# A conditional layer and expert MLP on one core: weight loads on GpSimd that wait for step events, and a reordered first phase

## The chip, the cores and the metric

One core of one Trainium2 chip runs the whole program. The time is the device time of one execution in microseconds (us), as the median of several runs. Engines are named as in the profile: PE (TensorE), PEld (its weight load), DVE (VectorE), ACT (ScalarE), POOL (GpSimd) and SP (SyncE).

## The reference

Input `x` is 32 samples of 128 tokens by 512 values. Two residual layers follow each other:

```python
# layer 0: shared weights and 8 rank-16 pieces, mixed by cond[b, e]
out  = einsum('btc,oc->bto', x, W_base) + b_base
h    = einsum('btc,erc->bter', x, As)
x    = x + out + 2.0 * einsum('bter,eor,be->bto', h, Bs, cond)
# layer 1: one expert of 8 for each sample, expert = argmax(cond[b])
up     = x @ W_up[expert].T + b_up[expert]
gate   = x @ W_gate[expert].T + b_gate[expert]
hidden = silu(up) * gate
x      = x + hidden @ W_down[expert].T + b_down[expert]
```

All in float32. The kernel splits each operand into a high part and a low part and makes each product with three matmuls: high by high, high by low, low by high.

## The kernel before, in words

**Phase 1: eight groups of four samples (layer 0).** In a group PE does 20 products for `x` (for each of four blocks `k` of the input: one for the rank part, `low_ps`, and four for the base part, `base_ps[m]`), then four products that bring the rank part back, which need `low_hi` and `low_lo`. These are 72 matmuls of 128x512. ACT makes `x_hi` of the next group, block by block, as soon as PE has used the block (`x_used`), then `low_hi`; DVE makes `x_lo`, scales the rank part (`low`), makes `low_lo`, adds the base result to `xg` and turns it (`turn`) for a copy in token order. `xg` has three buffers, `x_hi` and `x_lo` one each. SP stores the turned copy (`nat_scratch`, four DMAs), loads `x` of the group three ahead once ACT's store of `x1` from that buffer has landed, and loads chunks of the first expert's weights into a ring of four. ACT and DVE split two chunks in each of the groups 1 to 6.

After group 0 DVE computes `table`: the 32 samples sorted by expert, a word for each sample (does a run of equal experts begin here, before, after), the expert of each run and the number of runs. Readers of `table` wait for `table_ready`.

**Phase 2: 32 steps of one sample (layer 1), in sorted order.** Step `s` on PE is four quarters (up, gate, up, gate: 48 matmuls into `q_ps`) and then the down product of sample `s-2` (24 matmuls): 72 matmuls. With this input the runs begin at the steps 0, 5, 9, 15, 21, 23, 25 and 30. A run's weights are 12 chunks of 512 KB: 0 to 4 ("early") are split one step before the run begins, 5 to 7 ("mid") in its first step, 8 to 11 (the down weights) two steps after the start, and each goes to the place of the old run's chunk when PE has used that.

What orders the work in a step, engine by engine (all queues are strictly in order):

- DVE: mid chunks if a run begins; `seed_down(s-2)`, which puts residual and down bias into a PSUM bank and waits for `resid_loaded` and for `bias_down_loaded` of the run of sample `s-2` (L765 to L772); `hidden_low(s-2)`; `gated(s, 0)`; `turn_hidden(s, 0)`; down chunks, early chunks 0 and 1; `x1_low(s+1)`; `gated(s, 1)`; `turn_hidden(s, 1)`; early chunks 2 to 4.
- PE waits, ahead of the down product, for `d_seeded`, for `hid_lo_ready`, and for DVE's signal on each down chunk (given also when there is nothing to split, L837).
- SP: output store, `load_hidden(s-1)` (four DMAs of 128 KB, behind `hidden_low(s-2)` and the store of the hidden tile), load of `x1` for `s+2`, `load_resid(s-1)`, store of the hidden tile.
- POOL: for each run `r` from 1 on: up and gate bias and chunks 0 to 7 of run `r+1`, then chunks 8 to 11 and last the down bias of run `r` itself. It begins as soon as DVE has split the early chunks of run `r`, at the end of the step before `r` begins.

## Time and profile before

| | |
|---|---|
| median of 3 runs | 702.15 us (701.76 to 703.12) |
| the profiled execution | 703.93 us |
| its span in the trace | 702.2 us |
| matmuls | 2889, of them 9 to warm up |
| busy, share of the span | PE 96%, PEld 78%, DVE 52%, ACT 42%, POOL 8% |
| DMA | 146.49 MB, mean 209 GB/s |

The profile is of one execution, 1.8 us longer than the median of the others and 1.7 us longer than its own span. PE is busy nearly all the time, so the time is the number of matmuls times their pace plus what PE waits and what it runs at the lower clock. What matters is where PE stands idle and what ended each wait.

### The profile page before, as it was taken

How to read it: one execution, taken by the hardware profiler on the slowest of the kernel's cores; microseconds unless marked ns; L12 is line 12 of the kernel's file. 1: busy time of each engine (PE TensorE's matmuls, PEld its weight loads, DVE VectorE, ACT ScalarE, POOL GpSimd, SP SyncE). 2: the span in 40 equal slices, each digit the busy share in tenths (PEclk: the TensorE clock that was granted, in tenths of full speed). 3: DMA queues.
4: the chain of work that ended last, by engine and by line, in shares of the span. 5: the costliest groups of instructions: out<-in, count | busy, mean ns of one | idle time of the engine just before them, and what ended most of it. 6: DMA issues, size and time to landing. Idle time of an engine off the chain costs nothing.

```text
span 702.2 us, 11431 instructions
## 1 busy us (share of the span) xinstructions
PE 671.2 (96%) x2889; PEld 547.8 (78%) x2889; DVE 364.6 (52%) x495; ACT 297.9 (42%) x432; POOL 54.0 (8%) x109
## 2 busy tenths in 40 slices
PE   8997999998899999999999999999998989999987
PEld 5875888876688878887888878888876877888865
DVE  5848676543236435634633725436547474536533
ACT  4123223313236445725434625335456573535522
POOL 0000000002000300120000300000403031100000
PEclk9998999999999999999999999999998999999999
DMA  8198788548733983397343595333888879653241
GB/s 270 61 346 264 250 254 255 143 128 308 201 141 105 346 296 119 140 373 257 111 128 111 218 364 164 105 130 109 315 297 320 306 286 333 206 207 105 91 131 48
DMA packets 78276, 146.49 MB, mean 209 GB/s; under 512 B 7090, under 2 KB 42931, under 8 KB 76339
## 3 DMA queue, kind: packets, MB, share of 16 engines
q1 hardware_dynamic: 59184, 83.12, 37.2%
q0 software_dynamic: 13888, 54.53, 21.2%
q10 hardware_dynamic: 5186, 8.67, 3.5%
q14 instruction: 15, 0.11, 0.0%
q8 instruction: 3, 0.05, 0.0%
HBM read 104.35 MB, written 41.94 MB: 208 GB/s over the span
## 4 chain that ended last, share of the span: by engine, by line
PE 60%; DMA 16%; DVE 9%; issue 6%; SPq 5%; ACT 2%; DVEq 2%; ACTq 0%
PE bank L899 20%; PE bank L900 20%; PE bank L901 20%; DMA row<-nat_scratch 11%; DVE w_lo L675 3%; DVE hid_split L795 2%; DMA xg<-x_t 2%; DMA late<-hid_scratch 2%; SPq L285 2%; SPq L234 1%; DMA hid_scratch<-late 1%; SPq L206 1%; DVE early L781 1%; DVE xg L739 1%; ACT w_hi L511 1%
## 5 line engine op out<-in xcount | busy, mean ns | idle before, releaser
L899 PE MATMUL bank<-w_hi,x_split 128*128 128x512 f32 x520 | 202.6, 390 | 3.8 <-DVE x_split L675 3.8
L901 PE MATMUL bank<-w_hi,x_split 128*128 128x512 f32 x520 | 202.3, 389 | 0.0
L900 PE MATMUL bank<-w_lo,x_split 128*128 128x512 f32 x520 | 202.3, 389 | 0.0
L463 ACT ACTIVATE bank<-bias 128x512 f32 (+1 forms) x128 | 76.4, 598 | 111.5 <-DVE early L781 98.9
L899 PEld LDWEIGHTS bank<-w_hi,x_split 128*128 128x128 f32 x520 | 97.6, 188 | 25.4 <-DVE x_split L675 3.8
L899 PE MATMUL bank<-w_hi,hid_split 128*128 128x512 f32 x248 | 100.3, 404 | 16.0 <-DVE w_lo L675 8.9
L901 PEld LDWEIGHTS bank<-w_hi,x_split 128*128 128x128 f32 x520 | 97.6, 188 | 20.3
L900 PEld LDWEIGHTS bank<-w_lo,x_split 128*128 128x128 f32 x520 | 97.6, 188 | 20.1
L900 PE MATMUL bank<-w_lo,hid_split 128*128 128x512 f32 x248 | 99.0, 399 | 0.0
L901 PE MATMUL bank<-w_hi,hid_split 128*128 128x512 f32 x248 | 98.5, 397 | 0.0
L769 DVE TENSOR_TENSOR bank<-row,bias 128x512 f32<-128x512 f32 x32 | 22.4, 700 | 127.4 <-DMA row<-nat_scratch 88.9
L479 ACT ACTIVATE hid_split<-late 128x1024 fp32r<-128x1024 f32 x31 | 32.9, 1062 | 131.0 <-PE bank L901 79.2
L781 DVE TENSOR_TENSOR early<-bank,early 128x512 f32<-128x512 f32 x64 | 43.9, 687 | 74.6 <-PE bank L901 73.5
L675 DVE TENSOR_TENSOR w_lo<-raw,w_hi 128x1024 fp32r<-128x1024 f32 x54 | 63.2, 1211 | 22.0 <-ACT w_hi L511 20.0
L899 PEld LDWEIGHTS bank<-w_hi,hid_split 128*128 128x128 f32 x248 | 47.9, 193 | 29.7 <-issue 7.3
L899 PE MATMUL bank<-x_hi,l_hi 128*128 128x512 f32 x160 | 63.1, 395 | 0.9 <-DVE x_lo L675 0.9
L900 PE MATMUL bank<-x_lo,l_hi 128*128 128x512 f32 x160 | 63.0, 394 | 0.0
L901 PE MATMUL bank<-x_hi,l_lo 128*128 128x512 f32 x160 | 62.9, 393 | 0.0
L901 PEld LDWEIGHTS bank<-w_hi,hid_split 128*128 128x128 f32 x248 | 48.1, 194 | 10.4
L493 ACT ACTIVATE early<-bank 128x512 f32<-128x512 f32 x64 | 37.8, 590 | 43.1 <-PE bank L901 43.1
L900 PEld LDWEIGHTS bank<-w_lo,hid_split 128*128 128x128 f32 x248 | 48.2, 194 | 9.8
L398 ACT ACTIVATE x_hi<-xg 128x512 fp32r<-128x512 f32 x32 | 19.9, 630 | 77.6 <-PE bank L901 60.1
(89 smaller groups left out, 599.7 us busy)
## 6 DMA issues: line engine op xcount, KB each, us to landing
raw<-l_w POOLq DMA_DIRECT2D x42, 512.0 KB, 8.6
raw_late<-l_w POOLq DMA_DIRECT2D x42, 512.0 KB, 12.3
hid_scratch<-late SPq DMA_DIRECT2D x32, 512.0 KB, 2.8
late<-hid_scratch SPq DMA_DIRECT2D x124, 128.0 KB, 2.9
nat_scratch<-turned SPq DMA_DIRECT2D x32, 256.0 KB, 4.5
bias<-l_b POOLq DMA_DIRECT2D x8, 1024.0 KB, 5.4
row<-nat_scratch SPq DMA_DIRECT2D x32, 256.0 KB, 3.0
out<-row SPq DMA_DIRECT2D x32, 256.0 KB, 2.1
```

The costliest lines, as they stand in the source:

```text
L285: sp.dma_start(into[j * QUAD:(j + 1) * QUAD, :].rearrange("b (i m) -> b i m", i=NQ), quads[j]).then_inc(hid_loaded, 16)
L398: nc.scalar.activation(xk(x_hi, k), xk(xg[n], k), ACT.Copy).then_inc(x_hi_ready, 1)
L463: nc.scalar.activation(q_ps[q][:, :], bias[:, bass.ds((run % 2) * BIAS + q * N, N)], ACT.Copy).then_inc(q_seeded, 1)
L479: nc.scalar.activation(hid_hi[:, :].rearrange("p (k i a) -> p i k a", k=KH, i=NQ), hid_t[:, :].rearrange("p (i k a) -> p i k a", k=KH, i=N ...
L493: nc.scalar.activation(act_up[:, :], q_ps[2 * half][:, :], ACT.Silu).then_inc(silu_ready, 1)
L675: return nc.vector.tensor_tensor(lo, whole, hi.bitcast(F32), ALU.subtract)
L769: nc.vector.tensor_tensor(d_ps[n][:, :].rearrange("t (k i a) -> t k i a", k=KD, i=NQ), resid[:, :].rearrange("t (i k a) -> t k i a", k=KD, ...
L781: nc.vector.tensor_tensor(hidden[half][:, :], q_ps[2 * half + 1][:, :], act_up[:, :], ALU.mult).then_inc(h_ready, 1)
L795: nc.vector.tensor_tensor(hid_lo[:, :].rearrange(by_quad, k=KH, i=NQ), hid_t[:, :].rearrange("p (i k a) -> p i k a", k=KH, i=NQ), hid_hi[: ...
L899: nc.tensor.matmul(dst, still_hi, moving_hi, start=first and not onto, stop=False, skip_group_check=onto)
L900: nc.tensor.matmul(dst, still_hi, moving_lo, start=False, stop=False, skip_group_check=onto)
L901: return nc.tensor.matmul(dst, still_lo, moving_hi, start=False, stop=last, skip_group_check=onto)
```

## The change

Five things change.

1. **POOL waits for steps.** `table` gets a row `T_START`: the first sample of each run. In iteration `r` POOL waits, before the loads for run `r+1`, until the hidden tile of sample `start-1` has been loaded (in step `start`), and before the down chunks of run `r` until that of sample `start` has been (in step `start+1`). Ahead of the loop, run 1's early chunks go first, the bias after them, and the mid chunks wait for the first hidden load. The first bias loads wait for three turned groups in place of one. Behind the sort, DVE has four more small instructions for the row.
2. **First chunks two per group.** SP issues chunks `2g` and `2g+1` behind the loads of group `g`; before, it issued chunks 0 to 3 ahead of everything and the others a group earlier.
3. **Rank product first.** From group 1 on PE does the four rank products of a group before the 16 base products. ACT makes `low_hi` after the first block of the next `x_hi` and not after the third; DVE makes one block of `x_lo` ahead of `low_lo` and three behind it.
4. **Last group and step 0.** The split `x1` of even samples lies in a free `xg` buffer, so ACT and DVE split sample 0 early in group 7. The load of `x1` for sample 1 is issued by ACT in step 0, behind `silu(0, 0)`, and not by SP.
5. `WARM` goes from 9 to 11.

```diff
@@ constants
-WARM = 9
+WARM = 11
@@ gpsimd
-            pool.wait_ge(turn_done, GS)
+            pool.wait_ge(turn_done, 3 * GS)
...
                 pool.wait_ge(raw_early_free, EARLY)
-                pool.wait_ge(raw_mid_free, MID)
...
+                for c in range(EARLY):
+                    load_chunk(expert, c)
                 load_bias(expert, BIAS)
-                for c in range(UG):
+                pool.wait_ge(raw_mid_free, MID)
+                pool.wait_ge(hid_loaded, 16 * NQ)
+                for c in range(EARLY, UG):
                     load_chunk(expert, c)
             with pool.Fori(1, E) as r:
                 with pool.If(runs > r):
+                    start = pool.value_load(table[0:1, bass.ds(r + T_START, 1)], min_val=1, max_val=B)
                     with pool.If(runs > r + 1):
                         expert = entry(pool, T_EXPERT, r + 1, E - 1)
-                        wait_converted(EARLY - 1, r)
+                        pool.wait_ge(hid_loaded, start * 16 * NQ)
                         pool.wait_ge(bias_loaded, r * 16 + 16)
                         load_bias(expert, ((r + 1) % 2) * BIAS)
                         for c in range(UG):
                             wait_converted(c, r)
                             load_chunk(expert, c)
                     expert = entry(pool, T_EXPERT, r, E - 1)
+                    pool.wait_ge(hid_loaded, start * 16 * NQ + 16 * NQ)
                     for c in range(UG, CHUNKS):
@@ sync
-            for c in range(FIRST_RING):
-                load_chunk(first, c)
...
-                for c in range(2 * g + 2, 2 * g + 4):
-                    if FIRST_RING <= c < CHUNKS:
+                for c in range(2 * g, min(2 * g + 2, CHUNKS)):
+                    if c >= FIRST_RING:
                         wait_converted(c - FIRST_RING)
-                        load_chunk(first, c)
+                    load_chunk(first, c)
...
-            load_x1(1, 1)
@@ scalar
-                for k in range(KD - 1):
+                for k in range(KD):
                     if k == 0:
                         act.wait_ge(x_loaded[(n + 1) % XB], loaded)
                     next_x_high(g + 1, (n + 1) % XB, k)
-                low_high(g)
-                next_x_high(g + 1, (n + 1) % XB, KD - 1)
+                    if k == (KD - 2 if g == 0 else 0):
+                        low_high(g)
...
+                if start == 0:
+                    for m, stores in enumerate((3, 4, 2)):
+                        act.wait_ge(x1_stored[m], 16 * stores)
+                    sample = entry(act, T_SAMPLE, 1, B - 1)
+                    act.dma_start(x1[1][:, :], x1_dram[bass.ds(sample, 1)].rearrange("a p n -> p (a n)")).then_inc(x1_loaded[1], 16)
...
+            act.wait_ge(x1_stored[0], 16 * 3)
+            act.wait_ge(turn_done, (G - 1) * GS)
+            x1_high(0, 0, used=False)
             act.wait_ge(x1_made, (G - 1) * KD + 1)
             seed(0, 3, 0)
-            act.wait_ge(x_used, G * KD)
-            x1_high(0, 0, used=False)
@@ tensor
+                if not first:
+                    pe.wait_ge(low_scaled, g)
+                    for k in range(KD):
+                        pe.wait_ge(x_lo_ready, g * KD + (k + 1))
+                        low_part(k)
```

On SP, behind `table_ready`, the turned copy of group 0 and the load of `x` for group 3 stood behind four chunk loads (`raw` is the ring). Before:

```order
L206 TENSOR_LOAD table [waits table_ready]
L206 ISA x2
L220 ISA
L220 DMA raw<-l_w 128x1024
...
L220 DMA raw<-l_w 128x1024
L234 DMA nat_scratch<-turned 32x16x128 [waits turn_done]
L234 DMA nat_scratch<-turned 32x16x128 x3
L228 DMA xg_60<-x_t 128x2048 [waits turn_done,x1_stored0]
L234 DMA nat_scratch<-turned 32x16x128 [waits turn_done]
```

With the change:

```order
L209 TENSOR_LOAD table [waits table_ready]
L209 ISA x2
L237 DMA nat_scratch<-turned 32x16x128 [waits turn_done]
L237 DMA nat_scratch<-turned 32x16x128 x3
L231 DMA xg_60<-x_t 128x2048 [waits turn_done,x1_stored0]
L223 ISA
L223 DMA raw<-l_w 128x1024
...
L237 DMA nat_scratch<-turned 32x16x128 [waits turn_done]
```

The turned copy and the `x` load are now first, and two chunk loads follow them in place of four ahead.

On ACT in group 1 (`xg_62` is the `x` of group 2) the split of the rank result stood behind three blocks of `x_hi`. Before:

```order
L398 ACTIVATE x_hi<-xg_62 128x4x128 [waits x_used,x_loaded2]
L398 ACTIVATE x_hi<-xg_62 128x4x128 [waits x_used] x2
L417 ACTIVATE low_hi<-low 128x512 [waits low_scaled]
L398 ACTIVATE x_hi<-xg_62 128x4x128 [waits x_used]
L412 ACTIVATE w_hi<-raw 128x1024 [waits ring_loaded0]
L412 ACTIVATE w_hi<-raw 128x1024 [waits ring_loaded1]
L423 DMA x_scratch<-xg_61 128x4x512 [waits x1_made]
```

With the change:

```order
L403 ACTIVATE x_hi<-xg_62 128x4x128 [waits x_used,x_loaded2]
L422 ACTIVATE low_hi<-low 128x512 [waits low_scaled]
L403 ACTIVATE x_hi<-xg_62 128x4x128 [waits x_used] x3
L417 ACTIVATE w_hi<-raw 128x1024 [waits ring_loaded0]
L417 ACTIVATE w_hi<-raw 128x1024 [waits ring_loaded1]
L428 DMA x_scratch<-xg_61 128x4x512 [waits x1_made]
```

`low_hi` moves up by two blocks; both chunk splits still stand ahead of the store of `x1`, and wait for chunks that SP now issues later.

On POOL, in the loop over runs (`raw` and `raw_late` are the weight chunks, `bias` 128x2048 the up and gate bias, 128x512 the down bias). Before:

```order
L375 ISA [waits raw_early_free]
L340 ISA [waits bias_loaded]
L340 DMA bias<-l_b 128x2048
L349 REGISTER_ALU
L334 ISA [waits raw_early_free]
L334 DMA raw<-l_w 128x1024
...
L334 ISA [waits raw_down_free]
L334 DMA raw_late<-l_w 128x1024
...
L344 ISA [waits bias_down_loaded]
L344 ISA
L344 DMA bias<-l_b 128x512
```

With the change:

```order
L379 ISA [waits hid_loaded]
L340 ISA [waits bias_loaded]
L340 DMA bias<-l_b 128x2048
L349 ISA
L334 ISA [waits raw_early_free]
L334 DMA raw<-l_w 128x1024
...
L349 ISA [waits hid_loaded]
L334 ISA [waits raw_down_free]
L334 DMA raw_late<-l_w 128x1024
...
L344 ISA [waits bias_down_loaded]
L344 ISA
L344 DMA bias<-l_b 128x512
```

The first wait is on the hidden load, and there is a second one ahead of the down chunks; the down bias stays the last load of a run.

## Rows read from the trace of the kernel before

**Rows 1.** Waits of TensorE: releasing line, us in total, times, longest us

```profile
PE bank L899 <- DVE w_lo L675: 8.9, 3, 4.0
PE bank L899 <- DVE low_lo L675: 5.5, 2, 4.7
PE bank L899 <- DVE x_split L675: 3.8, 3, 2.2
PE bank L899 <- DVEq L837: 3.4, 4, 1.1
PE bank L899 <- DVE hid_split L795: 2.5, 1, 2.5
PE bank L899 <- DVEq L827: 1.2, 1, 1.2
```

**Rows 2.** Timeline, PE, groups 1 and 2: start us, us, instruction, [idle before <-releaser]

```profile
24.73 0.39 PE L899 MATMUL bank<-x_hi,l_hi 128*128 128x512 f32 x1
...
38.11 0.39 PE L901 MATMUL bank<-x_hi,l_lo 128*128 128x512 f32 x1
...
60.63 0.80 PE L899 MATMUL bank<-low_hi,l_hi 128*128 128x512 f32 x1 [4.69 <-DVE low_lo L675]
```

**Rows 3.** Windows: PE PEld DVE ACT POOL busy (x), PEclk, DMA share, GB/s

```profile
6.40:10.40 4.00, 3.92 (x9) 3.15 (x10) 1.67 (x3) 2.26 (x4) 0.00 (x0) 1.00 1.07 342
60.60:65.10 4.50, 4.47 (x11) 3.52 (x12) 2.30 (x4) 1.67 (x2) 0.00 (x0) 0.51 0.92 320
187.00:191.40 4.40, 4.28 (x12) 3.41 (x13) 3.16 (x5) 2.80 (x5) 0.00 (x0) 0.61 0.62 172
540.30:546.50 6.20, 6.17 (x15) 4.93 (x16) 5.12 (x6) 0.36 (x1) 2.65 (x5) 0.52 1.01 345
```

**Rows 4.** Timeline, SP, groups 1 and 2

```profile
36.63 7.22 SPq L234 DMA_DIRECT2D nat_scratch<-turned  x4
43.95 2.47 SPq L228 DMA_DIRECT2D xg<-x_t  x1
```

**Rows 5.** Timeline, ACT, group 2

```profile
56.07 1.67 ACT L398 ACTIVATE x_hi<-xg 128x512 fp32r<-128x512 f32 x3 [15.01 <-DMA xg<-x_t]
```

**Rows 6.** Timeline, DVE, table code behind group 0

```profile
32.05 0.41 DVE L666 TENSOR_TENSOR wide<-wide,sort_rows 1x256 f32<-1x256 f32 x1
```

**Rows 7.** Timeline, ACT, steps 0 and 2

```profile
160.00 0.63 ACT L458 ACTIVATE x_split<-early 128x512 fp32r<-128x512 f32 x1 [7.13 <-DMA early<-x_scratch]
...
184.56 1.06 ACT L479 ACTIVATE hid_split<-late 128x1024 fp32r<-128x1024 f32 x1 [10.03 <-DMA late<-hid_scratch]
```

**Rows 8.** Timeline, POOL, step 5

```profile
227.59 0.53 POOL L340 DMA_DIRECT2D bias<-l_b  x1 [61.60 <-DVEq L695]
...
238.03 0.54 POOL L344 DMA_DIRECT2D bias<-l_b  x1 [0.32 <-issue]
```

**Rows 9.** Timeline, SP, step 5

```profile
235.86 1.77 SPq L285 DMA_DIRECT2D late<-hid_scratch  x4
...
239.65 0.36 SPq L264 DMA_DIRECT2D row<-nat_scratch  x1
```

**Rows 10.** Timelines, DVE and PE, step 6

```profile
252.53 0.70 DVE L769 TENSOR_TENSOR bank<-row,bias 128x512 f32<-128x512 f32 x1 [12.71 <-DMA row<-nat_scratch]
...
255.38 0.50 PE L899 MATMUL bank<-w_hi,hid_split 128*128 128x512 f32 x1 [1.09 <-DVEq L837]
```

**Rows 11.** Source L344, window 236 to 240: the down bias issued at 238.03

```profile
DMA to landing us min/median/max: 18.2/18.2/18.2
```

**Rows 12.** Source L285, window 264 to 270: four hidden loads issued 264.1 to 265.5

```profile
DMA to landing us min/median/max: 2.6/2.8/3.8
```

**Rows 13.** Timelines, DVE and PE, step 23

```profile
535.90 0.70 DVE L769 TENSOR_TENSOR bank<-row,bias 128x512 f32<-128x512 f32 x1 [0.78 <-DVE w_lo L675]
...
539.09 2.32 DVE L675 TENSOR_TENSOR w_lo<-raw_late,w_hi 128x1024 fp32r<-128x1024 f32 x2
...
540.33 0.80 PE L899 MATMUL bank<-w_hi,hid_split 128*128 128x512 f32 x1 [3.02 <-DVE w_lo L675]
```

More of the change, by code:

```diff
@@ L714, in group @@
                     sort_samples()
-                elif not last:
-                    for k in range(KD - 2):
-                        x_low(g + 1, (n + 1) % XB, k)
                 dve.wait_ge(low_done, g + 1)
@@ L731, in group @@
                 if not last:
-                    for k in range(0 if first else KD - 1, KD):
+                    for k in range(0 if first else 1, KD):
                         x_low(g + 1, (n + 1) % XB, k)
+                else:
+                    x1_low(0, 0)
                 for m in range(KD):
-                    if last and m == 1:
-                        x1_low(0, 0)
                     dve.wait_ge(base_done, g * KD + (m + 1))
@@ L907, in group @@
                         pe.wait_ge(l0_lo_ready, k + 1)
-                    pe.wait_ge(x_lo_ready, g * KD + (k + 1))
-                    x_parts = xk(x_hi, k), xk(x_lo, k)
-                    a = slice(k * L0C, k * L0C + ER)
-                    if k == 0 and not first:
-                        pe.wait_ge(low_scaled, g)
-                    got = product(low_ps[:, :].rearrange("p (s t) -> p s t", s=GS), l0_hi[:, a], l0_lo[:, a], *x_parts, k == 0, k == KD - 1)
-                    if k == KD - 1:
-                        got.then_inc(low_done, 1)
+                        pe.wait_ge(x_lo_ready, k + 1)
+                        low_part(k)
                     for m in range(KD):
```

32 lines of the change are left out of this document (22 added, 10 removed).

## The prediction

> **What bounds the kernel now.** I read the page first: PE is busy through the whole span, so the next view is the list of PE's waits [rows 1], and then the timeline and the windows around each of them. Within a group the matmuls follow each other every (38.11 - 24.73) / 59 = 0.227 us [rows 2]. All 2880 matmuls at that pace are 653 us of the 702.2 us span. Of the other 49 us about 6.5 pass before the first product and 3.6 behind the last one; the rest is waits, 25.3 us [rows 1], and stretches at the lower clock. These stretches are in the windows [rows 3]: the granted clock is 0.5 to 0.6, so 1.2 GHz for most of the window, and a matmul takes some 0.42 us. They follow waits of 4.69 us [rows 2], 2.5 us (the one for `hid_split`) [rows 1] and 3.02 us [rows 13]; the longest wait for `x_split`, 2.2 us [rows 1], had none behind it. The loss behind a wait is read from the counts: 11 matmuls in 4.5 us are 2.0 us too long, 12 in 4.4 us are 1.7, 15 in 6.2 us are 2.8 [rows 3]. A matmul behind a wait also lasts 0.50 and not 0.39 us [rows 10]: 0.1 us for each.
>
> So a wait of PE counts in full, and a long one costs about 2 us more. I go through the parts of the change by which wait each one meets.
>
> **Phase 1.** The large wait stands in group 2: 4.69 us for `low_lo` [rows 2], and 2.0 of slow clock: 6.8 with the restart. `low_lo` waits for `low_hi`, ACT is in order, and ACT had stood 15.01 us for the `x` of group 3 [rows 5]. SP issued that load at 43.95, behind 7.22 us of issuing the turned copy [rows 4], behind four chunks of 512 KB. With the change no chunk is ahead. The copy is issued when group 0 is turned, 1.3 us later than 36.63 (the longer table, below), so at 37.9; the `x` load is issued at 37.9 at the earliest and 7.22 us later if the queue clogs all the same. I estimate 41, since 2 MB less stand in it, and 6 of the former 12.1 us (43.95 to 56.07) to its landing: 47. Chunks 0 and 1 follow it; I put them at 49.5 and 51. ACT splits both by 52 and makes `low_hi` of group 2 at about 54; `low_lo` follows at 55. PE ends the base part of group 1 at 38.3, waits 1.1, does 12 matmuls, starts group 2 at 42.2 and wants `low_lo` 60 matmuls later, at 55.8. That gives -6.8, with a margin of 1 us, since ACT now waits for chunks that were there before: I add 0.5 for that, and 10 for the worst case, a chunk wait of several us in groups 2 and 3. Later groups repeat the pattern with a cycle of about 15 us (store of `x1`, load of `x`, chunks, two splits) against 16.3 us of a group: nothing.
>
> The rank product first: in group 1 DVE is the bound. Its four added instructions are two of 256 elements at 0.41 us [rows 6] and two short ones, 1.3 us with their gaps; against that the rank result is there when DVE comes. The wait there of 0.8 us (5.5 - 4.7) [rows 1] becomes 1.1: +0.3. PE needs all four blocks of `x_lo` 2 us into a group; the last `x_hi` can start 2.7 us before the group ends, and two operations of 0.7 us follow: no wait. The warm matmuls lie in PE's idle time ahead of the first product. Nine matmuls ran slow at the start [rows 3]: if the clock rises earlier, up to 1.8 us could go, but the sort on DVE sets when `low` of group 0 starts, so I take -0.2, and keep +0.1 and -1.8 as ends. Moving the first bias loads costs nothing, no one reads them before group 7. **Phase 1: -6.2.**
>
> **From group 7 to step 2.** Three waits for `x_split`, 3.8 us, and one for `hid_split`, 2.5 us [rows 1], with 1.7 of slow clock and 0.4 of restarts: 8.4. The first (0.7) goes, since sample 0 is split before the group ends. For the second, `x1` of sample 1 landed at 160.00 [rows 7] because SP issued it behind the turned copy of group 7. ACT issues it behind `silu(0, 0)`, which needs quarter 0 (12 matmuls, 2.7 us), and behind the last store of `x1`; by an estimate that is 6 to 7.5 us into step 0. If it lands in 3 to 4 us like quiet loads of half its size [rows 12], it is there at 9 to 11.5; two splits of 0.6 to 0.7 us follow, and PE asks 48 matmuls, 10.9 us, into the step. So 0 to 2.0 of the 2.2 us stay, I leave 0.8. The hidden load of sample 0, which ACT waited for 10.03 us [rows 7], shared the DMA engines with eight chunks and the bias of run 1. Now five chunks and the bias go first and the mid chunks wait for this very load: nothing of POOL's stands behind the first burst when it is issued. ACT had stood 10.03 us and PE only 2.5, so it need come no more than 2.5 earlier. The third and fourth go, I keep 0.2. **-7.3**, ends -8.4 and -3.
>
> **The runs.** Six steps behind the starts of runs lose 3.4 + 1.2 us for the down product (L837 and L827, five waits) [rows 1] and, in steps 23 and 25, which split mid and down chunks together, 3.0 and 1.9 of the 8.9 us for `w_lo` (the other 4.0 is step 31's successor, the tail, and stays). With 2.8 of slow clock behind step 23 and the restarts this is 13.0 us. The cause stands in the timelines of steps 5 and 6 [rows 8 to 10]: POOL starts at 227.59, and the residual that SP issues at 239.65 reaches DVE at 252.53, after 12.71 us of waiting; PE goes on at 255.38. With the change the hidden load of step 5 (issued at 235.86, the last of the four at 237.2) meets quiet queues and lands as the quiet ones do, 3.8 us behind its issue at most [rows 12]: 241.0. The residual gets through beside POOL's first packets. So the five waits go, and step 23 and 25 keep about 1.5 each, since DVE has mid chunks, `seed_down`, `hidden_low` and more ahead of the down chunk.
>
> **What is late next.** The down bias of run 1 is the last thing in POOL's queue. Before, it was issued at 238.03 and landed 18.2 us later [rows 8, 11], at 256.2: from POOL's first issue to its last landing are 28.6 us. `seed_down(5)` needs it in step 7. With the change POOL's first issue is at 241.4. Step 6 reached its down product at 255.38 - 1.1 - 0.1 = 254.2, so it began 48 matmuls earlier, at 243.3; without the loss step 7 begins at 259.6 and PE asks for the down product at 270.5. The split into two bursts doesn't help: the second one is released by the hidden load of step 6, which now itself runs beside the first burst and takes the 12 us that loads take there, so the chunks queue up without a gap. The same bytes take the same 28.6 us: the bias lands at 270.0. From its landing DVE has `seed_down`, `hidden_low`, `gated`, `turn_hidden` and the first down chunk: 4.43 us from 535.90 to PE's start at 540.33 [rows 13], and 0.3 from landing to start. PE goes on at 274.7: **a wait of 4.2 us**, and as above 2.0 of slow clock and 0.1: 6.3. Ends: one more hidden store (512 KB) falls into the burst, at 345 GB/s [rows 3] 1.5 us, so a wait of 5.7 and 2.8 of clock; if the queue runs 2 us shorter, 2.2 and no slow clock. This comes in the steps 7, 11, 17 and 23 alike (25.2), in step 27 a little less, since the burst of step 25 starts late (5.5), and step 25 keeps 1.5, its run having started behind a long step 23. Sum 32.2 against 13.0: **+19.2**, ends -0.5 and +30.
>
> All these are terms for PE. The last run's down chunks wait for the hidden load of step 31; they go alone and land before ACT wants them, behind the down product of sample 29: 0. Total: -6.2 - 7.3 + 19.2 = +5.7 us. The profiled execution would go from 703.93 to 709.6; the median of the runs, 1.8 lower, from 702.15 to about **707.9**.
>
> **Rivals.** (1) *In time.* If the burst runs at the 345 GB/s that both queues reach together [rows 3], its 7.6 MB take 22 us, the down bias is there at 263.4, before 270.5 - 4.7 = 265.8, the point from which this decides, and PE never waits for it. Then the runs cost 2.5 in place of 13.0, and the time is 702.15 - 6.2 - 7.3 - 10.5 = 678.2. Against it: over the whole burst of step 5 the trace shows 28.6 us, and the stretch after it will carry no less of SP's traffic. The Trainium skill, page "DMA: Bandwidth & Descriptors", section on the anatomy of one DMA on the SWDGE path, gives 2.0 us plus bytes over 436 GB/s for one DMA; as an estimate 19.4 us for the 7.6 MB, and 678.2 us for the kernel; the trace's 28.6 us don't agree. (2) *Late, but short.* Waits of 2.2 us leave the clock alone, as after `x_split`: 5 x 2.3 + 1.5 = 13.0, the same as before, and the front part's gain of 13.5 is left: 689, to 698 with some slow stretches. (3) *The front part fails.* ACT stands for chunks 0 to 3 in groups 1 and 2, `low_hi` is late behind them again, and the gain of 6.8 becomes a loss of about 3: 718. (4) *It doesn't do what it says*: if the row of starts came out low, POOL's waits would be met at once, the runs would cost their 13.0 as before and the time would be 689.
>
> **How the numbers follow.** 0.2% of the time, 1.4 us, is what a measurement of this kernel can tell. Forecast 0.60, with its own range 700 to 715; in time 0.12; late but short 0.14; front fails 0.08; without effect 0.03; else 0.03. Gains and losses are of the same size here: with 13.5 from the front and 13.0 to give back, five steps may lose 5.0 us each before the kernel is slower, and I expect 6.2. Faster: 0.12 + 0.14 + 0.03 and 0.02 of the forecast's low end, 0.31. Same: 0.08. Slower: 0.61. The range takes in cases two and four and the upper end: 687 to 717.
>
> **What would show it.** PE's wait in group 2 gone and `low_hi` there ahead of 55; the waits of the steps 6, 10, 16, 22 and 26 gone; new waits of about 4 us ahead of the down products of the steps 7, 11, 17, 23 and 27, with `seed_down` released by the down bias (L344's successor) and a clock of 0.5 behind each; POOL's first bias of run 2 about 14 us later in step 5 than before. Wrong would be: `seed_down` of step 7 released by the residual or by nothing, the down bias landing less than 6 us into step 7, or PE waiting in the groups 2 to 6.

## The result: 730.03 us, slower by 4%

| | before | after |
|---|---|---|
| median | 702.12 us (701.76 to 703.12, 4 runs) | 730.03 us (729.18 to 731.60, 4 runs) |
| ratio | | 1.0398, 95% interval 1.0374 to 1.0422 |
| span in the trace | 702.2 us | 729.9 us |
| mean granted clock | 0.985 | 0.974 |

The forecast was 707.9 us with a range of 687 to 717. The direction is right and the size is not: +27.9 us where +5.7 was said. The list of TensorE's waits in the trace of after has one line that holds nearly everything:

```profile
PE bank L909 <- DVE w_lo L692: 29.9, 7, 4.8
PE bank L909 <- DVE x_split_even L692: 2.0, 1, 2.0
PE bank L909 <- DVE low_lo L692: 1.8, 3, 1.0
```

Against [rows 1], the waits for the down product on L837 and L827 and for `hid_split` are gone, `low_lo` has fallen from 5.5 to 1.8 us, and `w_lo` has gone from 8.9 us in three waits to 29.9 in seven. Six of the seven stand ahead of the down products of the steps 7, 11, 17, 23, 25 and 27 (4.60, 4.47, 4.52, 3.94, 3.56 and 4.85 us); the seventh is the tail's 3.99, as before.

Step 7 is the one that the prediction worked out. POOL's timeline of after in the steps 5 to 7, how long the down bias issued at 253.99 took to land, and the timelines of DVE and PE in step 7:

```profile
230.27 0.53 POOL L340 DMA_DIRECT2D bias<-l_b  x1 [56.83 <-DMA late<-hid_scratch]
...
251.15 2.52 POOL L334 DMA_DIRECT2D raw_late<-l_w  x4 [15.04 <-DMA late<-hid_scratch]
253.99 0.54 POOL L344 DMA_DIRECT2D bias<-l_b  x1 [0.32 <-issue]
```

```profile
DMA to landing us min/median/max: 7.0/7.0/7.0
```

```profile
261.20 0.70 DVE L782 TENSOR_TENSOR bank<-row,bias 128x512 f32<-128x512 f32 x1 [15.33 <-DMA bias<-l_b]
261.81 1.22 DVE L808 TENSOR_TENSOR hid_split<-late,hid_split 128x1024 fp32r<-128x1024 f32 x1
...
264.39 4.59 DVE L692 TENSOR_TENSOR w_lo<-raw_late,w_hi 128x1024 fp32r<-128x1024 f32 x4
```

```profile
265.63 0.79 PE L909 MATMUL bank<-w_hi,hid_split 128*128 128x512 f32 x1 [4.60 <-DVE w_lo L692]
```

The reader is to see a chain. POOL starts when the hidden load has landed (230.27), its last transfer lands at 253.99 + 7.0 = 261.0, `seed_down` (L782) had stood 15.33 us for it, and from its start PE needs 4.43 us more, as in [rows 13]. The releaser that PE's row names, `w_lo`, is only the last link. From POOL's first issue to the last landing are 30.7 us. The profile's releasers put the bias as the cause; an experiment below takes it away.

Why 30.7 us, when the burst took 28.6 in the kernel before? The DMA rows of the two stretches, from POOL's first issue to the landing of the down bias, say it (q0 is POOL's queue, q1 SP's; packets, MB, share of the 16 engines). Before, 227.6 to 256.3:

```profile
DMA packets 3315, 9.78 MB, mean 341 GB/s; under 512 B 368, under 2 KB 946, under 8 KB 3186
q0 software_dynamic: 1952, 7.60, 73.1%
q1 hardware_dynamic: 1362, 2.17, 21.1%
```

After, 230.3 to 261.0:

```profile
DMA packets 3521, 10.46 MB, mean 341 GB/s; under 512 B 400, under 2 KB 912, under 8 KB 3393
q0 software_dynamic: 1952, 7.60, 71.7%
q1 hardware_dynamic: 1569, 2.85, 26.8%
```

The rate is the same, 341 GB/s for both queues together, and POOL's bytes are the same. SP moves 0.68 MB more in the longer stretch, and 0.68 MB at 341 GB/s are the 2.0 us.

Behind the wait stands the slower clock. The windows of after, with columns as in [rows 3], at the start and behind the wait of step 7:

```profile
6.40:10.40 4.00, 3.49 (x14) 2.93 (x15) 2.43 (x4) 2.62 (x4) 0.00 (x0) 1.00 1.09 356
265.60:270.10 4.50, 4.47 (x11) 3.50 (x12) 3.46 (x4) 0.01 (x1) 0.00 (x0) 0.50 0.63 162
270.10:273.00 2.90, 2.90 (x14) 2.36 (x13) 1.93 (x3) 0.60 (x1) 0.00 (x0) 0.97 0.04 14
```

At the start PE gets 14 matmuls into a window that held 9 before (the column of the clock is 1.00 in both, so here only the counts show it). Behind the wait the granted clock is 0.50, so 1.2 GHz, for 4.5 us: 11 matmuls where some 19 fit, about 2.0 us lost, as behind group 2 in [rows 3].

The front part, in PE's timeline (groups 1 and 2, and step 2) and DVE's (step 1):

```profile
38.97 0.50 PE L909 MATMUL bank<-low_hi,l_hi 128*128 128x512 f32 x1 [1.00 <-DVE low_lo L692]
56.01 0.50 PE L909 MATMUL bank<-low_hi,l_hi 128*128 128x512 f32 x1 [0.42 <-DVE low_lo L692]
165.57 0.49 PE L909 MATMUL bank<-w_hi,x_split_even 128*128 128x512 f32 x1 [2.00 <-DVE x_split_even L692]
```

```profile
164.06 0.71 DVE L801 STREAM_TRANSPOSE late<-hidden 128x512 f32<-128x512 f32 x1 [5.36 <-DMA hid_scratch<-late]
164.70 0.65 DVE L692 TENSOR_TENSOR x_split_even<-x,x_split_even 128x512 fp32r<-128x512 f32 x1
```

The wait of 4.69 us in group 2 is 0.42. In step 2 a wait of 2.00 us stands where 0.2 was said: DVE's turn of the hidden tile has to wait until the store of the old one is out (it is issued at 153.42, between run 1's early chunks, which POOL issues from 151.46 to 153.81), and the split of `x1` is queued behind it.

**What no step of the prediction holds** is in plain sight in the timelines of PE in quiet water, with no wait and the full clock. First before, then after, each 24 matmuls long:

```profile
199.50 0.39 PE L901 MATMUL bank<-w_hi,x_split 128*128 128x512 f32 x1
...
204.94 0.39 PE L901 MATMUL bank<-w_hi,x_split 128*128 128x512 f32 x1
```

```profile
199.50 0.40 PE L910 MATMUL bank<-w_lo,x_split_even 128*128 128x512 f32 x1
...
205.10 0.40 PE L910 MATMUL bank<-w_lo,x_split_even 128*128 128x512 f32 x1
```

Before, 24 matmuls take 5.44 us, 0.2267 each; after, 5.60 us, 0.2333 each. With the mean over whole quarters (first start to last start, over their number) it is 0.2266 against 0.2334, in every step of phase 2 and in none of phase 1. 2304 matmuls by 0.0068 us are **15.7 us**. The instructions are the same. What is not the same is where their operands lie: `T_START` makes `table` eight words longer, and every tile placed behind it moves by 32 bytes.

The account, from the starts of matmuls: from the first matmul of a stretch to the first of the next, less 0.2267 us for each matmul between them (so all that is lost in it). For after, the slower pace of its matmuls is taken out and stands in a row of its own.

| stretch | lost before | lost after | difference | predicted |
|---|---|---|---|---|
| up to the first product | 6.5 | 6.9 | +0.4 | 0 |
| phase 1, up to the first matmul of step 0 | 10.9 | 3.0 | -7.9 | -6.9 |
| steps 0 to 2 | 8.2 | 2.8 | -5.4 | -6.6 |
| steps 3 to 31 | 18.5 | 43.6 | +25.1 | +19.2 |
| pace of phase 2 | 0 | 15.7 | +15.7 | 0 |
| sum | | | +27.9 | +5.7 |

The wait of 0.7 us ahead of step 0 lies in the row of phase 1 here. The prediction has it in its second part, so 0.7 of its -7.3 stands with its -6.2.

### The profile page after: what moved, and what is told of

It reads as the page before. It is cut to its first block, busy times and chain, and to the rows that moved or that the text cites. A ratio compares the mean times of both kernels' runs of the same rounds, so it can differ in the third digit from the quotient of the medians.

```text
span 729.9 us, 11484 instructions
## 1 busy us (share of the span) xinstructions
PE 690.7 (95%) x2891; PEld 552.1 (76%) x2891; DVE 366.8 (50%) x499; ACT 302.0 (41%) x432; POOL 54.0 (7%) x109
## 4 chain that ended last, share of the span: by engine, by line
PE 57%; DMA 23%; DVE 9%; issue 5%; SPq 2%; ACT 1%; DVEq 1%; POOLq 0%; POOL 0%; ACTq 0%
PE bank L909 19%; PE bank L911 19%; PE bank L910 19%; DMA late<-hid_scratch 10%; DMA bias<-l_b 7%; DMA hid_scratch<-late 4%; DVE hid_split L808 2%; DVE w_lo L692 1%; SPq L286 1%; DMA raw<-l_w 1%; DMA l_raw<-l_w 1%; DVE hidden L794 1%; DVE xg L752 1%; ACT hid_split L484 1%; DMA early<-x_scratch 1%
## 5 line engine op out<-in xcount | busy, mean ns | idle before, releaser
L909 PE MATMUL bank<-w_hi,hid_split 128*128 128x512 f32 x248 | 105.0, 424 | 29.9 <-DVE w_lo L692 29.9
L909 PE MATMUL bank<-w_hi,x_split_even 128*128 128x512 f32 x264 | 104.5, 396 | 2.0 <-DVE x_split_even L692 2.0
L911 PE MATMUL bank<-w_hi,x_split_odd 128*128 128x512 f32 x264 | 104.4, 396 | 0.0
L910 PE MATMUL bank<-w_lo,x_split_even 128*128 128x512 f32 x264 | 104.4, 396 | 0.0
L910 PE MATMUL bank<-w_lo,hid_split 128*128 128x512 f32 x248 | 103.4, 417 | 0.0
L911 PE MATMUL bank<-w_hi,hid_split 128*128 128x512 f32 x248 | 103.0, 415 | 0.0
L909 PE MATMUL bank<-w_hi,x_split_odd 128*128 128x512 f32 x256 | 101.4, 396 | 0.3 <-DVE x_split_odd L692 0.3
L911 PE MATMUL bank<-w_hi,x_split_even 128*128 128x512 f32 x256 | 101.2, 396 | 0.0
L910 PE MATMUL bank<-w_lo,x_split_odd 128*128 128x512 f32 x256 | 101.2, 396 | 0.0
L794 DVE TENSOR_TENSOR hidden<-bank,early 128x512 f32<-128x512 f32 x64 | 44.1, 689 | 103.9 <-PE bank L911 103.8
L782 DVE TENSOR_TENSOR bank<-row,bias 128x512 f32<-128x512 f32 x32 | 22.4, 700 | 137.0 <-DMA bias<-l_b 75.2
L909 PEld LDWEIGHTS bank<-w_hi,hid_split 128*128 128x128 f32 x248 | 50.2, 202 | 45.0 <-DVE w_lo L692 28.6
L484 ACT ACTIVATE hid_split<-late 128x1024 fp32r<-128x1024 f32 x31 | 32.9, 1061 | 112.3 <-PE bank L911 93.6
L909 PEld LDWEIGHTS bank<-w_hi,x_split_even 128*128 128x128 f32 x264 | 49.6, 188 | 14.4 <-issue 2.4
L911 PEld LDWEIGHTS bank<-w_hi,hid_split 128*128 128x128 f32 x248 | 50.0, 202 | 12.6
L910 PEld LDWEIGHTS bank<-w_lo,hid_split 128*128 128x128 f32 x248 | 50.3, 203 | 12.0
```

The source lines that it names most:

```text
L484: nc.scalar.activation(hid_hi[:, :].rearrange("p (k i a) -> p i k a", k=KH, i=NQ), hid_t[:, :].rearrange("p (i k a) -> p i k a", k=KH, i=N ...
L782: nc.vector.tensor_tensor(d_ps[n][:, :].rearrange("t (k i a) -> t k i a", k=KD, i=NQ), resid[:, :].rearrange("t (i k a) -> t k i a", k=KD, ...
L794: nc.vector.tensor_tensor(hidden[half][:, :], q_ps[2 * half + 1][:, :], act_up[:, :], ALU.mult).then_inc(h_ready, 1)
L909: nc.tensor.matmul(dst, still_hi, moving_hi, start=first and not onto, stop=False, skip_group_check=onto)
L910: nc.tensor.matmul(dst, still_hi, moving_lo, start=False, stop=False, skip_group_check=onto)
L911: return nc.tensor.matmul(dst, still_lo, moving_hi, start=False, stop=last, skip_group_check=onto)
```

## The experiments

Theory: two losses. **W**, the down bias, last of POOL's burst, holds `seed_down`, and with it the six down products. **P**, the 32 bytes make the matmuls of phase 2 slower. Rivals to W: the down chunks themselves are late, or the longer wait is a result of the order of phase 1. Rivals to P: the releases of semaphores, DMA traffic, or the new tile for the even samples set the pace, and not the addresses. Runs whose name begins with a_ start from the changed kernel, those with b_ from the kernel before. Each ratio is to the kernel before as it was measured beside the run (medians of 702.5 to 703.5 us).

### The address alone: b_pad

The kernel before, with 32 unused bytes:

```diff
         table = place("table", T_LEN, I32)
+        place("pad", 8)
```

> The kernel before with 32 unused bytes behind `table`: the tiles after it are moved by 32 bytes, as the change moves them, and nothing else differs. Theory A: the pace of phase 2 goes from 0.2266 to 0.2334 us, phase 1 stays at 0.2266; 15.7 us more, some of it hidden where PE waited for something else: 715 to 718 us. Rival B: nothing changes, 702 us.

712.48 us, ratio 1.0133 (1.0097 to 1.0169). The matmuls of phase 2 take 0.2334 us, those of phase 1 0.2268. So P holds without anything else of the change: a tile that nobody reads costs 1.3%. It costs 10 and not 15.7 us (13 to 16 were expected) since the steps are longer, some of the waits of [rows 1] shrink (in step 6 from 1.1 to 0.39 us, in step 2 from 2.5 to 1.28), and the slow clock behind those of the steps 2 and 23 goes. The windows behind these two waits, with columns as in [rows 3]:

```profile
187.30:191.40 4.10, 4.07 (x18) 3.31 (x19) 3.07 (x5) 2.71 (x5) 0.00 (x0) 1.00 0.62 164
544.90:549.00 4.10, 4.09 (x18) 3.31 (x19) 3.36 (x3) 0.00 (x0) 1.62 (x4) 1.00 1.03 366
```

In step 23 PE waits 2.64 us here and keeps the clock of 1.00, where it waited 3.02 before and lost it.

### Another distance, and the parts of the change at it: a_pad, a_old_pool, a_bias_first

a_pad is the change with that pad (64 bytes in all). a_old_pool is a_pad with POOL's loop and its waits as before. a_bias_first is a_pad with:

```diff
                     pool.wait_ge(hid_loaded, start * 16 * NQ + 16 * NQ)
+                    pool.wait_ge(bias_down_loaded, r * 16)
+                    load_bias_down(expert, (r % 2) * BIAS)
                     for c in range(UG, CHUNKS):
...
-                    pool.wait_ge(bias_down_loaded, r * 16)
-                    load_bias_down(expert, (r % 2) * BIAS)
```

> The changed kernel with 32 unused bytes behind `table`, so that every tile placed after it stands 64 bytes behind its old place and not 32. Theory A (the address sets the pace): the matmuls of phase 2 come every 0.2266 us again and not every 0.2334, 2304 matmuls x 0.0068 us = 15.7 us less: 714 us. The waits ahead of the down products of steps 7, 11, 17, 23, 25 and 27 stay at 3.5 to 5 us, or grow by up to 0.3 us each, since the burst takes the same time and a step is 0.5 us shorter. Rival B (the slow pace belongs to this chip or to the changed instruction stream): the pace stays at 0.2334 us and the time within 2 us of 730.

> The changed kernel, padded as in a_pad, but with the loop over runs on GpSimd, and the loads ahead of it, as in the kernel before. It is what the other parts of the change bring alone. If my account of the parts holds: 702.1 less 13 to 15 us for groups 1 and 2 and the way to step 2 (the old loads of run 1 bring back up to 3.5 us of that), so 687 to 691 us, with waits of about 1 us in steps 6, 10, 16 and 22 as before, and none ahead of the down product of steps 7, 11, 17. The rival, that the front parts cost something: above 702 us.

> The changed kernel, padded as in a_pad, with the down bias of a run issued ahead of its four down chunks and not behind them. Theory A (`seed_down` waits for the last load of the burst, and all of DVE behind it): the down bias lands some 6 us earlier, at about 4 us into step 7; `seed_down` and `hidden_low` are done before `gated` could run, and the waits of 3.5 to 5 us in the steps 7, 11, 17, 23, 25 and 27 go down to under 1.5 us, without a fall of the clock: 714 - 35 = 679 us, 676 to 684. Rival B (the down chunks themselves land too late, and the bias is not what counts): the waits stay over 3 us, since the last chunk lands no earlier than before, and the time is over 705 us.

| run | us | ratio (95%) | pace of phase 2 |
|---|---|---|---|
| a_pad | 732.17 | 1.0421 (1.0378 to 1.0463) | 0.2334 |
| a_old_pool | 703.23 | 0.9997 (0.9971 to 1.0022) | 0.2332 |
| a_bias_first | 704.10 | 1.0014 (0.9987 to 1.0040) | 0.2332 |

64 bytes don't mend the pace: the idea that a tile must begin on a boundary of 64 bytes falls. The other two hold POOL's part fast: without it 29 us are gone, and with nothing but one DMA moved ahead of four, 28 us. Both times missed what was expected (687 to 691 and 676 to 684), by 12 us and more, since both counted on the old pace at 64 bytes; part of the rest is a wait for `low_lo` in group 4, 1.4 and 1.6 us, which some of the padded runs have and after has not. The waits and the timelines of a_bias_first:

```profile
PE bank L910 <- DVE w_lo L693: 8.1, 6, 4.0
```

```profile
251.97 0.54 POOL L345 DMA_DIRECT2D bias<-l_b  x1 [14.39 <-DMA late<-hid_scratch]
252.66 2.53 POOL L335 DMA_DIRECT2D raw_late<-l_w  x4
```

```profile
257.43 0.70 DVE L783 TENSOR_TENSOR bank<-row,bias 128x512 f32<-128x512 f32 x1 [10.08 <-DMA bias<-l_b]
```

The bias is issued at 251.97 and DVE seeds at 257.43, 4.6 us earlier than in a_pad (262.04); of the wait of 4.61 us in step 7 nothing over 0.4 is left, though the chunks are issued behind it. The waits of the steps 11, 17, 23 and 27 are under 0.5 us too. So it was the bias and not the down chunks: W is shown for five of the six places. Step 25 is the other: it waited 3.89 us in a_pad and keeps 2.86. DVE's row of its `seed_down`:

```profile
566.66 0.70 DVE L783 TENSOR_TENSOR bank<-row,bias 128x512 f32<-128x512 f32 x1 [0.78 <-DVE w_lo L693]
```

The bias, issued at 560.65, had landed 5.0 us later, at 565.7, and `seed_down` stood behind DVE's own splits of the mid chunks. PE goes on 4.43 us behind its start, at 571.09. So there the bias is 1 us of the wait, and the splits ahead of `seed_down` keep the rest.

### 128 bytes: a_p128, a_p128_bias_first, a_p128_old_pool

The same three with `place("pad", 24)`.

> The changed kernel with 96 unused bytes behind `table`, so that all tiles behind it stand 128 bytes behind their old place: their start is a multiple of 128 bytes again, as in the kernel before (it was 32 off in the changed kernel and 64 off in a_pad). Theory A2 (matmuls of phase 2 are faster where the tile that PE loads as weights starts at a multiple of 128 bytes): the pace is 0.2266 us again, 15.7 us less than the changed kernel: 714 us. Theory A3 (what counts is where tiles stand against each other or against something finer or coarser, 256 bytes say): the pace stays at 0.2334 and the time at 730 to 732.

> As a_p128, with the down bias ahead of the down chunks. Under A2 the 15.7 us of pace come off the 704.1 us of a_bias_first: 688 us, with the waits in the steps 7, 11, 17 and 27 still under 1.2 us or up to 0.4 us longer each, since PE is faster: 686 to 692. Under A3: 703 to 706.

> As a_p128, with the loop over runs on GpSimd as in the kernel before: the other parts of the change alone, at the old addresses. Under A2 703.2 - 15.7 = 687.5 us, plus up to 5 us where PE's shorter steps turn into longer waits behind the run starts (they were 1.0 to 1.3 us at the fast pace and 0.3 to 0.5 at the slow one): 687 to 693. Under A3: 702 to 706.

730.76 (1.0409, 1.0376 to 1.0442), 703.35 (1.0002, 0.9981 to 1.0023) and 701.15 us (0.9972, 0.9951 to 0.9992). The pace is 0.232 to 0.233, so a boundary of 128 bytes isn't it either. W repeats: 27.4 us for the order of one DMA, and step 25 keeps 2.97 us again.

### Distance or address: b_pad_xs, b_shift_all

Both start from the kernel before. b_pad_xs puts the pad behind `l0_lo`: the `x` tiles and all that lies over them move by 32 bytes, the split weights of layer 0 don't. b_shift_all puts it ahead of `w_hi`: everything moves.

> The kernel before with 32 unused bytes ahead of the `x` buffers: `x_hi` and `x_lo` (streamed in phase 1, and the place of the split `x1` and hidden tiles that PE loads as weights in phase 2) move by 32 bytes; the layer 0 weights (loaded as weights in phase 1) stay. If it is the tile loaded as weights that counts, phase 1 stays at 0.2266 us and phase 2 goes to 0.2334, so 712 us as in b_pad. If the streamed tile counts too, phase 1 gets slower by 576 x 0.007 = 4 us as well: 716. If the layer 0 tiles' place was the cause in b_pad, 702.

> The kernel before with 32 bytes of unused space ahead of the first tile, so that every tile stands 32 bytes further and all distances between them are unchanged. Theory, that only the distance between the tile loaded as weights and the tile streamed counts: pace 0.2266 us in both phases and 702 us. Rival, that the address of a tile itself counts (the tile loaded as weights must stand on a boundary): pace 0.2334 in both phases, 702 + 15.7 in the second phase and up to 4 more in the first: 718 to 722 us.

In b_pad_xs phase 1 is slow as well, for the first time. PE's timeline in group 5:

```profile
99.79 0.39 PE L900 MATMUL bank<-x_hi,l_hi 128*128 128x512 f32 x1
...
105.39 0.39 PE L900 MATMUL bank<-x_hi,l_hi 128*128 128x512 f32 x1
```

24 matmuls in 5.60 us, 0.2333 each, and the kernel takes 714.81 us (1.0165, 1.0130 to 1.0200). In b_shift_all both phases go at 0.2266 to 0.2268, and it takes 703.52 us (1.0011, 0.9994 to 1.0027). All tiles stand 32 bytes off there, and nothing is lost. So no tile's own address counts. What fits all of these runs is **how the tile that is streamed stands to the tile that is loaded as weights**: in phase 1 `x_hi`, `x_lo` against `l0_hi`, `l0_lo`, in phase 2 `w_hi`, `w_lo` against the split `x1` and the split hidden tile. Which pair it is follows from which phase is slow in b_pad and in b_pad_xs; no run moved one of these tiles by itself.

### Which distance: a_p512, a_p512_old_pool, a_p512_bias_first, a_p256_old_pool

`place("pad", 120)` makes 512 bytes in all, `place("pad", 56)` 256.

> The change as it is, but with 480 bytes of unused space behind the table, so that every tile placed after the table (the x tiles and the tiles laid over them, the layer's split weights) stands 512 bytes further than in the kernel before, and the weight tiles placed ahead of the table stand where they were. Theory 512: what sets the pace of the matmuls is how the tile that is loaded as weights stands to the tile that is streamed, modulo 512 bytes (in the kernel before their distances are multiples of 512; plus 32 and plus 64 gave 0.2334 us a matmul in the second phase, plus 128 about 0.2326). Then the second phase goes at 0.2266 us a matmul again, its 2304 matmuls take 15.7 us less, and the time is 714 us (730 - 15.7), all waits as in the change. Rival: any distance other than that of the kernel before is slow (or it is not the address): pace 0.233, time 730.

> As the run with plus 512 bytes, with GpSimd's order and waits of the kernel before: only the edits of the first phase are left. Theory 512: the front alone brings what it brought at plus 128 (701.2) without the slow pace, so 701.2 - 14.5 (at plus 128 a matmul took about 0.2326 us) = 687 us, the waits in steps 23 and 25 as in the kernel before. Rival: 701 us at a pace of 0.2326.

> As the run with plus 512 bytes, and in each step's burst on GpSimd the bias of the down product goes ahead of the down chunks. Theory: both losses are gone, the wait of the step's last low part before the down product (27 us in all, as between 730.8 and 703.4 at plus 128 bytes) and the pace of the second phase (15.7 us): 687 to 688 us. Rival, that the pace is not set by the distance modulo 512: 703 us.

> The front edits alone (GpSimd's order and waits are those of the kernel before), with the tiles behind the table 256 bytes further than in the kernel before. If the pace of the matmuls hangs on the distance modulo 256 bytes: 0.2266 us in the second phase and 693 us, as at plus 512. If modulo 512: 0.232 to 0.233 and 701 us, as at plus 128.

| bytes further than before, `x1` against `w` | 0 | 32 | 64 | 128 | 256 | 512 |
|---|---|---|---|---|---|---|
| us a matmul, phase 2 | 0.2266 | 0.2334 | 0.2334 | 0.232 to 0.233 | 0.2266 | 0.2267 |

In the kernel before these distances are multiples of 256 bytes (`x1_split` to `w_hi` 186880 = 730 x 256, to `w_lo` 538 x 256). For the even samples the change also moves the split `x1` 16384 bytes (64 x 256) towards `w`, at every column of the table but the first, and they have the same pace as the odd ones. Every multiple of 256 that was tried is fast, and the three others are slow. The times:

| run | us | ratio (95%) |
|---|---|---|
| a_p512 | 723.82 | 1.0296 (1.0265 to 1.0326) |
| a_p512_bias_first | 697.19 | 0.9911 (0.9888 to 0.9935) |
| a_p512_old_pool | 693.18 | 0.9862 (0.9836 to 0.9888) |
| a_p256_old_pool | 694.43 | 0.9872 (0.9842 to 0.9902) |

The pace came out as expected in all four. The time did so only in a_p256_old_pool: 714, 687 to 688 and 687 us were expected for the first three. The waits of a_p512 say where most of its 10 us are:

```profile
PE bank L910 <- DVE w_lo L693: 36.1, 7, 5.8
```

36.1 us in place of 29.9, and 2.0 us more behind them at the slow clock and in restarts: POOL's burst is as long as it was (228.21 to 258.6 us, 30.4), and a PE that runs 3% faster stands at the down product earlier and waits longer (5.38 us in step 7 in place of 4.60, 5.76 in step 11 in place of 4.47). The pace and the waits aren't independent: such a wait gives back what the steps beside its burst have won. Also where the order of the bias is mended, or POOL's old waits are back, going from 128 to 512 bytes brings 6.2 us (703.35 to 697.19) and 8.0 us (701.15 to 693.18), not the 13 to 15 that the pace alone would give.

### The second wait on POOL: a_p512_one_wait, a_p512_bias_first_one_wait

```diff
                     expert = entry(pool, T_EXPERT, r, E - 1)
-                    pool.wait_ge(hid_loaded, start * 16 * NQ + 16 * NQ)
                     for c in range(UG, CHUNKS):
```

The second of the two also has the bias ahead of the down chunks (behind the wait for the first chunk's place).

> The change at plus 512 bytes (723.8 us) without the second of GpSimd's new waits, the one for the hidden tile of the sample one later ahead of the down chunks; the first one stays. Theory of the prediction, that the split into two bursts does nothing because the queue is never empty between them: the down bias lands when it did, the waits before the down products stay at 5.3 to 5.9 us, 724 us. Rival, that the second wait holds the down chunks and the bias back (its hidden load runs beside the burst and takes 10 us or more): waits of 1 to 3 us in their place, 700 to 710 us.

> As the last run, and the down bias goes ahead of the down chunks. Theory, that the second wait does nothing: 697 us, as with the bias first and both waits (697.2). Rival, that it holds the down chunks back: the waits of 3.0 us in steps 25 and 27 and those of about 1 us in steps 11, 17 and 23 go, 688 to 692 us.

716.10 us (1.0179, 1.0129 to 1.0228) and 691.64 us (0.9839, 0.9795 to 0.9882). The first lies between the 724 us of the theory and the 700 to 710 of its rival. PE's waits in a_p512_one_wait, and its POOL and DVE:

```profile
PE bank L909 <- DVE w_lo L692: 29.2, 7, 5.3
```

```profile
231.36 0.53 POOL L341 DMA_DIRECT2D bias<-l_b  x1 [57.26 <-DMA late<-hid_scratch]
...
240.86 0.54 POOL L345 DMA_DIRECT2D bias<-l_b  x1 [0.32 <-issue]
```

```profile
261.86 0.70 DVE L782 TENSOR_TENSOR bank<-row,bias 128x512 f32<-128x512 f32 x1 [15.53 <-DMA bias<-l_b]
```

The bias is issued 9.5 us behind the first DMA, not 22.5, and is there as late: 30.5 us from POOL's first issue to DVE's start, which was 30.6 in a_p512 (228.21 to 258.83). The two queues together move 345 GB/s in this stretch, as busy as in after. In the steps 7, 11, 17 and 23 PE waits 5.3, 4.9, 5.2 and 5.1 us, where it waited 5.4, 5.8, 5.6 and 5.3. So there the second wait does little. In the steps 25 and 27, whose bursts begin in the steps 23 and 25, it does more: 2.4 in place of 5.2 and 2.35 in place of 4.0. The timeline of POOL in after, in the steps 23 to 25, and how long the last chunk of the burst's first part, issued at 562.4, took to land, show why:

```profile
557.09 0.53 POOL L340 DMA_DIRECT2D bias<-l_b  x1 [13.97 <-DMA late<-hid_scratch]
...
580.01 2.52 POOL L334 DMA_DIRECT2D raw_late<-l_w  x4 [17.07 <-DMA late<-hid_scratch]
582.85 0.54 POOL L344 DMA_DIRECT2D bias<-l_b  x1 [0.32 <-issue]
```

```profile
L334 POOL DMA_DIRECT2D raw_late<-l_w x1: 528/528/528, 562.4 to 562.4; - x1
DMA to landing us min/median/max: 16.4/16.4/16.4
```

The first part has landed at 562.4 + 16.4 = 578.8, and POOL is let go for the second at 580.01: its queue stood empty for 1.2 us. In the burst that begins in step 5 the last chunk of the first part, issued at 235.6, took 17.4 us and landed at 253.0, and the second part was issued from 251.15 on. So the second wait costs something where the hidden load that ends it comes later than the end of the first part. In after that is so in the bursts that begin in the steps 23 and 25 (empty for 1.2 and 1.8 us, 32.8 and 32.9 us long) and not in the four before them (30.1 to 30.7 us). In a_p512_one_wait these two take 30.1 and 29.8.

With the bias first as well the kernel takes 691.64 us, 1.6% less than before. That is the lowest median here, but its interval overlaps those of a_p512_old_pool (693.18) and of the next run (692.85): that POOL's new waits are worth anything over its old loop isn't shown. The expectation gave it 688 to 692 us, for a reason that held in part: the waits of 0.9 us in step 11 and of 3.0 in step 27 go, but waits of 1.1 to 1.2 us remain in the steps 7, 17 and 23, and step 25 keeps 3.0 and waits another 1.7 ahead of that.

### Is it the bias in the kernel before as well: a_p512_old_pool_bias_first

POOL's loop as before, with `load_bias_down` ahead of the four down chunks.

> The front edits alone at plus 512 bytes (693.2 us), with the bias of the down product issued ahead of the down chunks in each burst. Theory: the down bias, last of a burst, is also part of what makes steps 23 and 25 wait 3.05 us each; with it first seed_down is done early, and each of these waits is 1 to 2 us shorter, with less slow clock: 690 us. Rival: the wait there is for the down chunk itself, and the time stays 693.

692.85 us (0.9861, 0.9837 to 0.9885) against 693.18: nothing that can be told. PE waits 3.00 and 3.05 us in the steps 23 and 25, as without it. There PE waits for DVE's splits and not for the bias, so the theory falls, and its rival holds as far as that the bias isn't the cause.

## Why the prediction missed

- **Phase 1, -6.2: right, a little small.** -7.0 without the wait ahead of step 0. The wait in group 2 fell from 4.69 to 0.42 us and its slow clock with it, and group 1 kept 1.00 (1.1 was said). Another 0.9 us went in group 0, where PE's first matmuls run fast (14 in place of 9 in the window at the start; 0.2 was said).
- **Group 7 to step 2, -7.3: -6.3.** The waits of step 0 and for `hid_split` went as said, and that of step 1 fell to 0.3. The step that failed is "The third and fourth go, I keep 0.2": in step 2 PE waits 2.00 us. The prediction followed the loads behind POOL's first burst and not the store of the hidden tile, which shares the queues with it.
- **The old waits of the runs, -13.0: right.** All five (steps 6, 10, 16, 22, 26) are gone; with what stood in 23 and 25 they were 14.4 in this account (18.5 less the tail's 4.1).
- **The new waits: the mechanism is right, and confirmed by a_bias_first; their size is not.** Predicted were a down bias that lands 10.4 us into step 7 and a wait of 4.2 us; it landed 11.3 us into it and the wait is 4.60. 2.0 us of slow clock were said and measured. Per place: 6.3 was said, and 6.9, 7.3, 6.3 and 6.9 came in the steps 7, 11, 17 and 23, and 6.9 in step 27 where 5.5 was said. The step that failed is "**The same bytes take the same 28.6 us**": the burst took 30.7, since the same bytes of POOL ran beside 0.68 MB more of SP. The prediction held 1.5 us for that as an end of its range and nothing in the sum. The other is "**step 25 keeps 1.5**": 5.3. In part it is the split into two bursts, of which the prediction says that it doesn't help and whose cost it puts at nothing; that holds for four bursts and fails for the two that begin in the steps 23 and 25. In part it is DVE's splits of the mid chunks, which keep 2.9 us of wait there when the bias comes first. Together 39.6 in place of 32.2 us.
- **Luck in the new waits.** That 4.2 and 4.60 lie so close is partly luck. The 4.2 was worked out for a PE at the old pace; at that pace (a_p512) step 7 waits 5.38 us and the six places lose 46.2 us, counted as in the account above, not 32.2. The slower matmuls of after hid a part of the miss.
- **The step that is missing: the pace.** "All 2880 matmuls at that pace are 653 us" was carried over from the kernel before as if it were a property of the instruction. It is one of the instruction and of where its two operands stand to each other, and the edit to `T_LEN` changed that. In the account of after it is 15.7 us, but not all of that can be had back: with the pace of before the change takes 723.8 us, 6 us less, since a faster PE waits longer. That is outside the range of 687 to 717 as well. So the pace explains 6 us of the 22 between forecast and result, and the new waits, 14.0 us above their sum at the pace that the prediction assumed, most of the other 16.
- **The rivals.** That the burst runs at 345 GB/s and is in time fell: 22 us were needed, and it took 30.7. The rate itself was right, 341 GB/s, but both queues share it, and only 7.60 of the 10.46 MB are POOL's. The estimate of 19.4 us from the Trainium skill ("DMA: Bandwidth & Descriptors", the anatomy of one DMA on the SWDGE path, the one that GpSimd's DMAs take) for the 7.6 MB is further from the 30.7 us here than from the 28.6 before: the trace doesn't agree, and has SP's loads and stores beside the burst. The front was to bring 13.5 us; in the trace of after it brings 13.3. With POOL's old loop and its old first burst it is worth 9.3 us (a_p512_old_pool, 693.18 against 702.5).

## What to carry to other kernels

Read the diff for what it does to addresses. A kernel that lays its tiles out one behind the other has a hidden coupling: 32 unused bytes cost 10 us in a kernel of 702 with no other change. Try to keep the distance of each pair of streamed and weight tiles a multiple of 256 bytes, and compare the start-to-start time of matmuls in quiet stretches as the first thing in a new trace.

A load that is made to wait for its turn doesn't get shorter; what stands last in its burst is late by as much. Put the small transfer that someone waits for (here 256 KB of bias) ahead of the large ones that nobody wants yet: here it is worth 27 us. And a saving in front of a wait that a DMA ends is given back in that wait, in part: of the 13 to 16 us that faster matmuls save in the count, 6 to 8 were left. When you carry the length of a burst over from one trace to another, count the bytes of every queue in it, not only of its own.

## What the runs showed of the hardware

The pace of the fp32 matmuls with 512 columns is 0.2266 us when the streamed tile and the one loaded as weights stand a multiple of 256 bytes from where they stood in the kernel before (0, 256, 512), and 0.2334 us at 32 and 64, 0.232 to 0.233 at 128: 3% for all of them, at the full granted clock. If both move together nothing changes. The Trainium skill ("TensorE: Matmul & The Clock Gate", "Step-by-step: what each phase is for") has it that the weights of the next tile load through a read port of their own and take no bandwidth from the running matmul. The count of matmuls and loads is the same in b_pad, b_shift_all and the kernel before (2889 each), and only the distance differs. A matmul whose pace hangs on where the two tiles lie doesn't fit two reads that never meet, and the measurement decides. But that it is these reads that meet isn't shown, and the mechanism was not found; whether it is the same with other types and sizes wasn't tried.

From POOL's first issue to its last landing, a burst of 7.6 MB takes 30.3 to 30.7 us in the steps 5 to 7, whether POOL issues it within 10 us (a_p512_one_wait) or in two parts within 24 (after), as long as its queue isn't empty between them. The two queues together move 341 to 345 GB/s in it, with a busy share of the DMA engines of 0.94 to 0.99, and what SP moves beside it, 2.17 MB before and 2.85 after, goes with 28.7 and 30.7 us.

A wait of TensorE of 3.02 us was followed by a granted clock of 0.52 (the kernel before, step 23), one of 2.64 us in the same place by a clock of 1.00 (b_pad), and one of 2.5 us in step 2 of the kernel before by 0.61. So here the length of a wait doesn't by itself say whether the clock falls.
